# Second attention's values and residual tokens in longer runs in DRAM, the first expert's weights issued earlier and split within the router's tail

## The chip, the cores and the metric

The kernel runs on one core of one Trainium2 chip. The metric is the device time in microseconds (us) of one execution. TensorE (PE) multiplies, VectorE (DVE), ScalarE (ACT) and GpSimd (POOL) do the elementwise work, SyncE (SP) only issues transfers (DMAs). Each engine runs its own program in its own order and waits for others at semaphores. DRAM is the chip's memory, SBUF the memory on the core, of 128 partitions, and PSUM the store into which TensorE writes.

## The reference, cut to what matters

Two layers over 4 batches of 1024 tokens with 256 channels, in float32. Each half of a layer adds to its input and is normed.

```python
x = layernorm(x + attention0(x))      # 16 heads of 16, normed and rotated q and k, softmax
x = layernorm(x + ffn0(x))            # down(silu(gate(x)) * up(x)), 768 hidden
x = layernorm(x + attention1(x))      # 8 heads of 32, causal, below
x = layernorm(x + experts(x))         # 16 experts, below

# attention1
scores = q @ k.T / sqrt(32) + head_scale * outer(q[:3] @ dir, k[:3] @ dir)
out = softmax(where(causal, scores, -inf)) @ v @ w_out.T

# experts: 1 zero, 1 copy, 2 constant, 12 with two matrices; capacity 512 tokens each
xn = rmsnorm(x) * norm_weight
gate, expert = top_k(softmax(xn @ router.T + bias), 2)
place = rank of the (token, choice) pair among all pairs of its expert, in order
keep = place < 512                    # later pairs are dropped
h = gelu(slots @ fc1.T + b1);  y = h @ fc2.T + b2      # the 12 experts
out = sum over a token's kept choices of gate * y, / sum of their gates
```

## The kernel before, in words

Work goes by blocks of 512 tokens (BLK, eight of them, two to a batch) and tiles of 128 tokens (P, four to a block). The stages follow one another: projections and attention of the first layer (to about 730 us), its output and its feed-forward part (phase_ffn0, to 1140), the second attention with most of the router (phase_layer1, to 1558), the router's tail (to 1635), twelve experts (to 1930), and the combination.

**What phase_ffn0 leaves in DRAM.** It computes x2, the tokens after the first layer, and from them the queries, keys and values of the second attention. ScalarE copies the values out of PSUM into vaug (L1403), per tile of tokens and head 32 columns, beside a column of ones that is set once (L1236), 64 in all (VS1). A block's values are stored by L1416, one row of 512 columns (2 KB) to a token. A block of x2 is stored by SyncE with L1214, one row of 256 columns (1 KB) to a token.

**The second attention.** A group is two heads of one batch; there are 16 groups, four to a batch. Each is worked off in 12 ticks (ROUNDS); T counts them, group g has ticks 12 g to 12 g + 11. In each tick PE multiplies keys by queries for a coming group's row maxima (L2667, L2672), for the scores (L2715) and probabilities by values (L2694). DVE takes the maxima (L2852), ACT the exponentials (L2812), POOL masks the diagonal (L2767). Once per group the maxima are turned by PE (L2678) and copied out by ACT (L2796).

SyncE's program sets when data come and go. Per group it issues in this order: the sums of the group before, second half (totals L1767, sums L1772), the load of its shares, first half (L1792), the store of its shares, second half (L1779), the sums of this group's first half, the rows of maxima (L2607), the load of shares of the group before, second half, then queries and keys of the group three further on (six transfers, L1545) and its values (L1551), and the store of this group's shares, first half. A share is one over the sum of exponentials, per head and token; it goes through DRAM so that it comes back spread over the partitions. Values of a group are read by load_values1 as 1024 rows of 128 columns.

**The router.** The class Routing weaves the router into the attention. Its units are the batches 0, 1 and 2 and the two blocks of batch 3; unit u starts at tick ORIGINS[u], and its steps stand at fixed ticks after that. WEIGH: DVE multiplies the sums by the shares (L1918). PROJECT: PE multiplies them by the output weights (L1828). STATS: DVE adds the projection to x2, which POOL loads in load_tokens (L1799), and takes the norm's statistics (L1931, L1925). TURN, LOGITS: PE transposes the tokens and multiplies them by the router's weights (L1840, L1852). After CHOICE, DVE picks two experts to a token and counts (to L2025), e_carry holds the counts so far (L2028). RANKS: PE adds the counts up (L1859 to L1863), and DVE makes slots of these (L2033 to L2060). SCATTER: POOL writes each tile's tokens to their experts' slots in DRAM by indirect transfers (L2085). In the tail, LAST_PE, LAST_DVE and the like gather the steps of the last two units at given ticks. FILLS are products of constants by which PE stays busy ahead of a step (L1813).

**The first expert's weights.** Routing holds its sums in the buffers of the first expert's weight matrices, w1 and w2, and its shares in the latter, so the matrices can come only when these are free: batch 2 was the last to use the buffers of expert 0. After the last shares SyncE waits for that (wait_weights_free, L1801) and issues load_up and load_down (L2108 to L2115), each a matrix and a bias. The rows of the first matrix are 4 KB, those of the second 1 KB. Each matrix is split by DVE into a high part (L2342) and the remainder (L2346), as expert 0 multiplies in three passes; for the first expert that is done after all of the router's steps on DVE, and before it takes the low halves of the expert's tokens (L2393). PE makes 50 warm-up products (L2242) when the first high part is there, waits for the expert's tokens (L2176), turns them (L2206), makes 8 more and starts (L2220, then L2235).

## Time and profile before

| | us |
|---|---|
| median of three runs | 1958.49 |
| the three runs | 1954.55, 1958.49, 1962.91 |
| profiled execution | 1964.34 |
| its span in the trace | 1962.6 |

| engine | busy us in the span | share |
|---|---|---|
| PE | 1808.0 | 92% |
| DVE | 1430.5 | 73% |
| ACT | 1124.7 | 57% |
| POOL | 518.7 | 26% |

The profile is of one execution. An engine is busy while it executes an instruction; waits, and the issue of transfers, do not count. The mean granted clock of TensorE was 0.949 of full speed. Where a view names a tile such as d_kst, it is the program's name of a buffer, with a letter for the stage ahead of it: d and x_k, x_q, x_v belong to the second attention, e to the router, w to the experts' weights, f to the experts.

### The profile page before, as it was taken

The page shows a single profiled execution, that of the slowest core. Times are in us where ns is not written, and L with a number is a line of the kernel's source. Part 1 is how long each engine was busy: PE and PEld are TensorE (multiplying, and loading weights), DVE is VectorE, ACT ScalarE, POOL GpSimd, SP SyncE. Part 2 cuts the span into 40 slices and gives each one's busy share as a digit, 9 for nine tenths or more (in the row PEclk, how much of TensorE's full clock was granted, in tenths as well). Part 3 has the DMA queues.
Part 4 walks back from the last instruction along what each step waited for, and adds up shares of the span by engine and source line. Part 5 has one row for each costly group of instructions (what it writes and reads, how often), then busy time and mean ns, then how long its engine had stood idle before and what let it go on. Part 6 is the DMA issues. An engine that isn't in the chain of part 4 may idle for free. (4 is left out here: it accounts for less than half of the span.)

```text
span 1962.6 us, 34781 instructions
## 1 busy us (share of the span) xinstructions
PE 1808.0 (92%) x12676; PEld 1179.1 (60%) x12676; DVE 1430.5 (73%) x2812; ACT 1124.7 (57%) x2228; POOL 518.7 (26%) x662
## 2 busy tenths in 40 slices
PE   8979999999999999799999889999999858899992
PEld 4545444444444444588888755555655547899992
DVE  7869999999999997367776465566666354666663
ACT  4635888888888888423223224455555423555554
POOL 5750000332000001222331122124333433244441
PEclk9976999999999999899999969999999979999996
DMA  4883734654354302114543365556663344456645
GB/s 166 291 241 45 118 82 89 145 140 128 56 82 78 64 16 85 41 44 147 159 125 118 135 175 129 122 117 159 142 149 85 93 140 118 126 142 151 154 91 184
DMA packets 164340, 238.98 MB, mean 122 GB/s; under 512 B 25689, under 2 KB 102010, under 8 KB 164192
## 3 DMA queue, kind: packets, MB, share of 16 engines
q1 hardware_dynamic: 130864, 171.48, 36.4%
q0 software_dynamic: 17216, 34.10, 7.0%
q10 hardware_dynamic: 16112, 31.46, 4.5%
q8 instruction: 89, 1.46, 0.3%
q14 instruction: 59, 0.48, 0.1%
HBM read 136.97 MB, written 96.60 MB: 119 GB/s over the span
## 5 line engine op out<-in xcount | busy, mean ns | idle before, releaser
L989 DVE TENSOR_REDUCE b_mx<-b_PM 128x1 f32<-128x512 f32 x1024 | 621.7, 682 | 22.9 <-PE b_PM L843 22.4
L965 ACT ACTIVATE b_probs<-b_PS 128x512 f32<-128x512 f32 x1000 | 523.9, 606 | 70.6 <-PE b_PS L897 55.3
L843 PE MATMUL b_PM<-b_kst,b_qst 48*128 48x512 f32 x888 | 281.2, 431 | 0.0
L2812 ACT ACTIVATE d_probs<-d_PS 128x512 f32<-128x512 f32 (+3 forms) x384 | 166.8, 496 | 188.4 <-PE d_PS L2715 178.8
L2852 DVE TENSOR_REDUCE d_mx<-d_PM 128x2 f32<-128x1024 f32 (+1 forms) x192 | 180.4, 951 | 114.1 <-PE d_PM L2667 58.9
L897 PE MATMUL b_PS<-b_qst,b_kst 50*128 50x512 f32 x744 | 256.8, 436 | 3.7 <-issue 1.5
L897 PEld LDWEIGHTS b_PS<-b_qst,b_kst 50*128 50x128 f32 x744 | 120.5, 184 | 164.9 <-ACT b_probs L965 147.3
L2767 POOL TENSOR_SCALAR_AFFINE_SELECT d_probs<-d_probs 128x128 f32<-128x128 f32 x256 | 75.6, 308 | 273.8 <-ACT d_probs L2812 269.1
L869 PE MATMUL b_PO<-b_probs,x_v 128*32 128x384 f32 (+2 forms) x2048 | 145.2, 390 | 0.0
L843 PEld LDWEIGHTS b_PM<-b_kst,b_qst 48*128 48x128 f32 x888 | 141.9, 184 | 5.4
L869 PE MATMUL b_PO<-b_probs,b_vst 128*32 128x384 f32 (+3 forms) x1960 | 143.0, 397 | 1.0 <-ACT b_probs L965 0.9
L785 POOL CAST b_mhalves<-b_maxima 128x16 fp32r<-128x16 f32 x32 | 6.3, 198 | 508.5 <-DVE b_maxima L998 508.5
L2403 DVE TENSOR_TENSOR f_h_low<-f_h,f_h_high 128x512 fp32r<-128x512 f32 x96 | 66.5, 693 | 78.7 <-ACT f_h_high L2290 78.7
L2304 POOL DMA_INDIRECT sums<-f_y,f_to x48 | 91.9, 1915 | 105.2 <-ACT f_y L2264 86.3
L1251 POOL TENSOR_TENSOR c_hT<-c_hidden,c_hT 128x512 fp32r<-128x512 f32 x48 | 64.8, 1350 | 207.3 <-DVE c_hT L1491 207.3
L2715 PE MATMUL d_PS<-d_qst,d_kst 98*128 98x512 f32 (+3 forms) x288 | 108.0, 392 | 9.2 <-ACT d_probs L2812 3.9
L843 PE MATMUL b_PM<-x_k,x_q 48*128 48x512 f32 x291 | 108.0, 508 | 6.8 <-DVEq L981 6.5
L2667 PE MATMUL d_PM<-d_kst,d_qst 96*128 96x512 f32 (+3 forms) x288 | 101.9, 371 | 2.4 <-DVE d_mx L2852 2.4
L897 PE MATMUL b_PS<-x_q,x_k 50*128 50x512 f32 x256 | 91.2, 447 | 0.6
L2264 ACT ACTIVATE f_y<-f_y,f_coef 128x256 f32<-128x256 f32 x48 | 24.5, 511 | 108.7 <-DVE f_y L2381 108.7
L2715 PEld LDWEIGHTS d_PS<-d_qst,d_kst 98*128 98x128 f32 x288 | 54.6, 193 | 53.0 <-issue 34.0
L2085 POOL DMA_INDIRECT slots<-e_xn,e_to_slot x64 | 69.7, 1089 | 47.4 <-DVE e_xn L1963 28.5
(302 smaller groups left out, 3771.6 us busy)
## 6 DMA issues: line engine op xcount, KB each, us to landing
halves<-a_parts SPq DMA_DIRECT2D x7, 2048.0 KB, 8.8
qk<-c_halves ACTq DMA_DIRECT2D x7, 2048.0 KB
w_w<-L_ffn_fc1T SPq DMA_DIRECT2D x12, 1024.0 KB
w_w<-L_ffn_fc2T SPq DMA_DIRECT2D x12, 1024.0 KB
b_qst<-halves SPq DMA_DIRECT2D x72, 128.0 KB, 4.4
b_kst<-halves SPq DMA_DIRECT2D x72, 128.0 KB, 7.7
d_qst<-qk SPq DMA_DIRECT2D x36, 256.0 KB, 5.1
d_kst<-qk SPq DMA_DIRECT2D x36, 256.0 KB, 7.4
```

The lines of the kernel that those rows point to most:

```text
L843: mm = pe.matmul(PM[n % MBANKS][:], qst[buf][at, p, first:first + P], kst[buf][at, p, kh * BLK:(kh + 1) * BLK], start=True, stop=True)
L869: mm = pe.matmul(PO[j * VS0:(j + 1) * VS0, cols], vst[g % BUFS][:, kt, j, :], probs[:, (R * G0 + i) % RING, cols], start=(kt == 0 and firs ...
L897: pe.matmul(score_bank(g, s)[:], kst[g % BUFS][at, p, kt * P:(kt + 1) * P], qst[g % BUFS][at, p, half * BLK:(half + 1) * BLK], start=True, ...
L965: act.activation(probs[:, s % RING], score_bank(g, s)[:], ACT.Exp).then_inc(exped, 1)
L989: dve.tensor_reduce(mx[:, half, (r * PAIRS0 + p) * TPH + t, kh:kh + 1], PM[n % MBANKS][:], AX.X, ALU.max)\
L2085: pool.indirect_dma_start(out=d["slots"], out_offset=bass.IndirectOffsetOnAxis(ap=self.to_slot[:, t, c:c + 1].bitcast(U32), axis=0), in_=s ...
L2304: pool.indirect_dma_start(out=d["sums1"], out_offset=bass.IndirectOffsetOnAxis(ap=index.bitcast(U32), axis=0), in_=src, in_offset=None, bo ...
L2667: mm = pe.matmul(PM[n % MTILES][:, j, 0:w], qst[g % BUFS][0:K, j, qt * P:(qt + 1) * P], kst[g % BUFS][0:K, j, kh * BLK:kh * BLK + w], star ...
L2715: pe.matmul(PS[bank(s)][:, 0:w], kst[g % BUFS][0:KM, j, kt * P:(kt + 1) * P], qst[g % BUFS][0:KM, j, q0:q0 + w], start=True, stop=True).th ...
L2767: pool.affine_select(out=near, in_=near, pattern=[[1, P]], compare_op=ALU.is_ge, fill=0.0, base=0, channel_multiplier=-1)\
L2812: act.activation(probs[:, s % RING, 0:w], PS[bank(s)][:, 0:w], ACT.Exp).then_inc(exped, 1)
L2852: dve.tensor_reduce(mx[:, :, qt, kh], PM[n][:, :, 0:keys(qt, kh)], AX.X, ALU.max).then_inc(max_taken[n], 1)
```

## The change

Values of the second attention lie in DRAM by batch, group and partition: a partition's part of a group is one run of 4 KB, and the store of a block writes runs of 2 KB. vaug and ScalarE's copy take the matching order. Residual tokens x2 are stored and loaded with four tokens to a partition, in one run of 4 KB. In Routing, the weighing stands one tick earlier, ranks and scatters one tick later, the last block's weighing on DVE eight ticks earlier in the tail's order, and the last projection has nine fewer filling products. The one wait for free weight buffers becomes two: SyncE issues the first expert's first matrix within group 13 and the second within group 15, each ahead of that group's store of shares. DVE splits the first matrix at the third tick after the attention (cut_first), ahead of the choice of the last units, and the second one after the low halves of the first expert's tokens.

```diff
--- before.py
+++ after.py
@@ -1156,7 +1156,7 @@
         std = a.sb("std", [P, 2, TPK])
         rstd = a.sb("rstd", [P, 2, TPK])
         halves = a.sb("halves", [P, HALVES1, 4, BLK])
-        vaug = a.sb("vaug", [P, 2, TPK, H1, VS1])
+        vaug = a.sb("vaug", [P, 2, HG1, TPK, G1, VS1])
         TR = [a.ps(f"TR{i}", [P, BLK]) for i in range(2)]
         PG = [a.ps(f"PG{i}", [P, BLK]) for i in range(2)]
         PU = [a.ps(f"PU{i}", [P, BLK]) for i in range(2)]
@@ -1211,7 +1211,7 @@
                     n, i, new = now
                     tok = slice(n * BLK, (n + 1) * BLK)
                     sp.wait_ge(S["x2_done"], (n + 1) * TPK)
-                    sp.dma_start(d["x2"][tok, :].rearrange("(t p) c -> p t c", p=P), x2[:, i])\
+                    sp.dma_start(d["x2"][tok, :].rearrange("(p t) c -> p (t c)", p=P), x2[:, i].rearrange("p t c -> p (t c)"))\
                       .then_inc(x2_out[i] if n < BLOCKS - 1 else shared.ffn_stored, 16)
             block_pipeline(sp, step, LAG)
             for k in range(4):
@@ -1233,7 +1233,7 @@
             last.then_inc(vset, 1)
             pool.wait_ge(vset, 1)
             for i in range(2):
-                last = pool.memset(vaug[:, i, :, :, D1:D1 + 1], 1.0)
+                last = pool.memset(vaug[:, i].rearrange("p g t j c -> p (g t j) c")[:, :, D1:D1 + 1], 1.0)
             last.then_inc(prep, 1)
             def step(b, h):
@@ -1400,7 +1400,8 @@
                         act.wait_ge(prep, PREP)
                     for t in range(TPK):
                         act.wait_ge(S["v_ready"], n * TPK + t + 1)
-                        act.activation(vaug[:, i, t, :, 0:D1], PO[t % 2][:, 0:DIM].rearrange("p (h c) -> p h c", h=H1),
+                        act.activation(vaug[:, i, :, t, :, 0:D1],
+                                       PO[t % 2][:, 0:DIM].rearrange("p (g j c) -> p g j c", g=HG1, j=G1),
                                        ACT.Copy).then_inc(S["v_copied"], 1)
                 if now := lagged(b, h, 0):
                     n, i, new = now
@@ -1413,8 +1414,8 @@
                     n, i, new = now
                     tok = slice(n * BLK, (n + 1) * BLK)
                     act.wait_ge(S["v_copied"], (n + 1) * TPK)
-                    act.dma_start(d["v1"][tok, :].rearrange("(t p) c -> p t c", p=P),
-                                  vaug[:, i].rearrange("p t h c -> p t (h c)"))\
+                    act.dma_start(values1(d, n // HPS)[:, :, i].rearrange("g p c -> p g c"),
+                                  vaug[:, i].rearrange("p g t j c -> p g (t j c)"))\
                        .then_inc(v_out[i] if n < BLOCKS - 1 else shared.ffn_stored, 16)
                     if n < BLOCKS - 1:
@@ -1545,10 +1546,15 @@
             sp.dma_start(stack[s * D1:(s + 1) * D1].bitcast(F32), rows.rearrange("(j p) n -> p j n", p=D1)).then_inc(arrived, 16)
+def values1(d, b):
+
+
+    return d["v1"][b * SEQ:(b + 1) * SEQ, :].rearrange("(g p i) c -> g p i c", g=HG1, p=P)
+
+
 def load_values1(sp, d, g, v, arrived):
-    hg, tok = g % HG1, slice(g // HG1 * SEQ, (g // HG1 + 1) * SEQ)
-    src = d["v1"][tok, hg * G1 * VS1:(hg + 1) * G1 * VS1].rearrange("(t p) c -> p t c", p=P)
-    sp.dma_start(v[:].rearrange("p t j c -> p t (j c)"), src).then_inc(arrived, 16)
+    src = values1(d, g // HG1)[g % HG1]
+    sp.dma_start(v[:].rearrange("p t j c -> p (t j c)"), src.rearrange("p i c -> p (i c)")).then_inc(arrived, 16)
 E_COPY, E_CONST, E_MLP = 1, 2, 4
@@ -1591,8 +1597,8 @@
     UNITS = [(0, TPB), (TPB, TPB), (2 * TPB, TPB), (3 * TPB, TPK), (3 * TPB + TPK, TPK)]
     ORIGINS = [48, 96, 144, 185]
     STEPS = 20
-    TICKS = 62
-    WEIGH, WEIGH_LAST = (8, 12), (1,)
+    TICKS = 63
+    WEIGH, WEIGH_LAST = (7, 11), (1,)
     PROJECT = (10, 14)
     STATS = (11, 15)
     AGGR = (16, 17)
@@ -1602,15 +1608,15 @@
     SEND_COPY = 24
     LOGITS = (27, 28, 29, 30)
     CHOICE = LOGITS[-1]
-    EXPS, RANKS = 33, 42
-    SCATTER = 46
+    EXPS, RANKS = 33, 43
+    SCATTER = 47
     BEHIND = SCATTER - SEND_COPY
     LAST_PE = {11: (10,), 31: (24,), 32: (CHOICE,), RANKS + 1: (RANKS,)}
     LAST_ACT = {24: (20,), 25: (22,), 26: (23,), 33: (24,), EXPS + BEHIND: (EXPS,)}
-    LAST_DVE = {20: (1, 2), 23: (10, 11, 12, 16, 18, 19), 24: (21,)}
+    LAST_DVE = {12: (1, 2), 23: (10, 11, 12, 16, 18, 19), 24: (21,)}
     LAST_DVE.update(zip(range(SCATTER, SCATTER + BEHIND), zip(range(SEND_COPY, SCATTER))))
     LAST_POOL = dict(zip(range(SCATTER + BEHIND, SCATTER + BEHIND + 2 * TPK), zip(range(SCATTER, SCATTER + 2 * TPK))))
-    FILLS = {("project", 6): 26, ("project", 7): 24, ("logits", 3, 0): 5, ("turn", 7): 8, ("logits", 4, 0): 5}
+    FILLS = {("project", 6): 26, ("project", 7): 15, ("logits", 3, 0): 5, ("turn", 7): 8, ("logits", 4, 0): 5}
     LEAD = TPB // 2
     SCAN_AT = [LEAD, LEAD, LEAD, LEAD, 2 * LEAD + TPB]
@@ -1796,12 +1802,15 @@
             pool.wait_ge(self.x3_done, b * TPB)
         for i in range(HPS):
             tok = slice(b * SEQ + i * BLK, b * SEQ + (i + 1) * BLK)
-            pool.dma_start(self.x2[:, i], d["x2"][tok, :].rearrange("(t p) c -> p t c", p=P)).then_inc(self.x2_in[i], 16)
-
-    def wait_weights_free(self, sp, b):
+            pool.dma_start(self.x2[:, i].rearrange("p t c -> p (t c)"),
+                           d["x2"][tok, :].rearrange("(p t) c -> p (t c)", p=P)).then_inc(self.x2_in[i], 16)
+
+    def wait_sums_free(self, sp, b):
         sp.wait_ge(self.projected, (b + 1) * HPS)
+
+    def wait_shares_free(self, sp, b):
         sp.wait_ge(self.logits_ready, self.parts_through(b if b + 1 < BATCH else len(self.UNITS) - 1))
@@ -2333,6 +2342,14 @@
             if n == 0:
                 add_plain(0)
+    def cut_first(dve):
+
+
+        dve.wait_ge(weights.w1_in[0], 32)
+        dve.tensor_copy(w1_high[:], w1[:, 0]).then_inc(w1_cut, 1)
+        dve.wait_ge(w1_cut, 1)
+        dve.tensor_tensor(w1_low[:], w1[:, 0], w1_high[:].bitcast(F32), ALU.subtract).then_inc(w1_done, 1)
+
     def vector(dve):
         def cut_weights(w, high, low, arrived, times, cut, done, n):
@@ -2384,13 +2401,13 @@
             n = s * 2 + i
             cuts = (cut_weights(w1[:, i], w1_high[:], w1_low[:], weights.w1_in[i], (s + 1) * 32, w1_cut, w1_done, n)
                     + cut_weights(w2[:, i], w2_high[:, i], w2_low[:, i], weights.w2_in[i], (s + 1) * 32, w2_cut, w2_done, n))
-            if is_first(s, i):
-
-                for cut in cuts:
-                    cut()
             for c in range(CD):
                 dve.wait_ge(x_high, n * CD + c + 1)
                 dve.tensor_tensor(xT[:, 1, c], TR[c][:], xT[:, 0, c].bitcast(F32), ALU.subtract).then_inc(x_low, 1)
+            if is_first(s, i):
+
+                for cut in cuts[2:]:
+                    cut()
             for t in range(ST):
                 if not is_first(s, i):
                     cuts[t]()
@@ -2407,7 +2424,7 @@
         for t in range(ST):
             sums(MLPS - 1, (MLPS - 1) % 2, t)
-    return sync, tensor, scalar, gpsimd, vector, over.end
+    return sync, tensor, scalar, gpsimd, vector, cut_first, over.end
 def combine(nc, ctx, d, tokens, end):
@@ -2581,7 +2598,7 @@
         route = Routing(nc, ctx, const, weights, tokens, PM, max_taken, entry)
         banks = ([PM[0][:, c] for c in range(CD)], [PM[1][:, 0], PM[1][:, 1], PS[0][:], PS[1][:]],
                  [PS[2][:, 0:DIM], PO[:, 0:DIM]])
-        experts_sp, experts_pe, experts_act, experts_pool, experts_dve, end = experts(nc, ctx, d, keep, weights, tokens, banks)
+        experts_sp, experts_pe, experts_act, experts_pool, experts_dve, cut_first, end = experts(nc, ctx, d, keep, weights, tokens, banks)
         combine_sp, combine_act, combine_dve = combine(nc, ctx, d, tokens, end)
         block = ctx.enter_context(nc.Block())
@@ -2631,18 +2648,22 @@
                         sp.wait_ge(pv_done, g * ROUNDS + RING // G1)
                     load(g + BUFS - 1)
+                if g == GROUPS - 3:
+                    route.wait_sums_free(sp, BATCH - 2)
+                    weights.load_up(sp, d, bass.ds(0, 1), 0)
+                if g == GROUPS - 1:
+                    route.wait_shares_free(sp, BATCH - 2)
+                    weights.load_down(sp, d, bass.ds(0, 1), 0)
                 route.store_shares(sp, d, g, 0)
             route.load_shares(sp, d, GROUPS - 1, 0)
             sums(GROUPS - 1, 1)
             route.store_shares(sp, d, GROUPS - 1, 1)
             route.load_shares(sp, d, GROUPS - 1, 1)
-            route.wait_weights_free(sp, BATCH - 2)
-            weights.load_up(sp, d, bass.ds(0, 1), 0)
-            weights.load_down(sp, d, bass.ds(0, 1), 0)
             for n in range((BATCH - 1) * HPS, BLOCKS):
                 sp.wait_ge(route.x3_done, (n + 1) * TPK)
                 tokens.store(sp, d, n, tokens.last_x3_out)
-            route.wait_weights_free(sp, BATCH - 1)
+            route.wait_sums_free(sp, BATCH - 1)
+            route.wait_shares_free(sp, BATCH - 1)
             weights.load_up(sp, d, bass.ds(1, 1), 1)
             weights.load_down(sp, d, bass.ds(1, 1), 1)
             sp.wait_ge(route.scattered, 16 * TOP_K * TILES)
@@ -2880,6 +2901,8 @@
                     route.invert_totals(dve, g, 0)
                 if 0 < g <= GROUPS and i == (LATE_TOTALS[1] if g < GROUPS else 2):
                     route.invert_totals(dve, g - 1, 1)
+                if T == GROUPS * ROUNDS + 2:
+                    cut_first(dve)
                 for u, k in Routing.at(T, Routing.LAST_DVE):
                     route.choose(dve, u, k)
             experts_dve(dve)
```

## Rows read from the trace of the kernel before

**Rows 1.** Windows by stage: PE, PEld, DVE, ACT, POOL busy us; clock; DMA share; GB/s.

```profile
850.00:1140.00 290.00, 273.37 (x1629) 238.72 (x1627) 191.82 (x419) 78.24 (x139) 68.64 (x47) 0.99 0.42 134
1140.00:1558.00 418.00, 387.90 (x2053) 229.99 (x2053) 249.63 (x550) 208.32 (x477) 130.19 (x317) 0.94 0.55 126
1558.00:1635.00 77.00, 47.24 (x276) 40.87 (x276) 32.87 (x131) 12.22 (x21) 34.73 (x31) 0.82 0.38 121
```

**Rows 2.** Waits of PE and DVE in the attention: total, times, longest, us.

```profile
PE d_PS L2715 <- DMA d_kst<-qk: 3.6, 2, 2.7
PE d_PS L2715 <- DMA x_k<-qk: 2.6, 1, 2.6
PE d_PM L1859 <- DVE e_carry L2028: 4.3, 2, 2.1
PE d_PM L1828 <- DVE w_w L1918: 4.3, 3, 1.5
PE d_PM L2667 <- DVE d_mx L2852: 3.9, 14, 0.7
...
DVE w_w L1918 <- DMA w_w<-shares: 1.0, 2, 0.7
```

**Rows 3.** Windows behind PE's pauses and beside the weights' loads.

```profile
1241.00:1247.00 6.00, 5.86 (x23) 3.25 (x24) 1.31 (x3) 2.82 (x6) 0.00 (x0) 0.72 0.20 46
1344.00:1350.00 6.00, 5.93 (x25) 3.22 (x26) 2.09 (x9) 2.15 (x5) 0.02 (x1) 0.72 0.17 46
1446.00:1455.00 9.00, 7.94 (x28) 4.03 (x28) 3.67 (x14) 2.79 (x7) 0.46 (x2) 0.62 0.18 48
...
1575.00:1580.00 5.00, 1.68 (x6) 1.33 (x6) 0.00 (x0) 0.00 (x0) 1.97 (x2) 0.50 0.93 330
1601.00:1611.00 10.00, 0.58 (x6) 0.36 (x5) 8.31 (x51) 1.74 (x3) 4.17 (x4) 0.63 0.76 249
```

**Rows 4.** Timeline of SyncE's issues in the attention: start, us, operation.

```profile
1195.64 0.55 SPq L1779 DMA_DIRECT2D shares<-e_totals  x1
1196.31 1.17 SPq L1767 DMA_DIRECT2D e_totals<-d_outT  x2
...
1204.68 5.01 SPq L1779 DMA_DIRECT2D shares<-e_totals  x1
1209.80 8.10 SPq L1767 DMA_DIRECT2D e_totals<-d_outT  x2
```

**Rows 5.** Chain of waits, 1080 to 1270: start, us, what.

```profile
1252.48 11.03 DMA d_kst<-qk
```

**Rows 6.** Line L1551, the loads of values.

```profile
DMA to landing us min/median/max: 3.9/12.2/17.2
```

**Rows 7.** Timeline of SyncE at the tail's start.

```profile
1559.48 0.52 SPq L1792 DMA_DIRECT2D w_w<-shares  x1
...
1567.97 0.56 SPq L1792 DMA_DIRECT2D w_w<-shares  x1
1568.63 0.40 SPq L2108 DMA_DIRECT2D w_w<-L_ffn_fc1T  x1
...
1571.65 3.18 SPq L2115 DMA_DIRECT2D w_b<-L_ffn_fc_bias  x1
```

**Rows 8.** Timeline of DVE and PE in the tail.

```profile
1564.86 0.69 DVE L1918 TENSOR_TENSOR w_w<-w_w 128x512 f32<-128x512 f32 x1 [9.91 <-issue]
...
1580.46 1.22 DVE L1931 TENSOR_TENSOR e_x<-e_x,d_PM 128x1024 f32<-128x1024 f32 x1 [14.24 <-remote]
...
1586.02 3.62 PE L1828 MATMUL d_PM<-e_wout,w_w 128*128 128x256 f32 x16
```

**Rows 9.** Timeline of POOL and DVE at the last scatters.

```profile
1619.74 2.75 POOL L2085 DMA_INDIRECT slots<-e_xn,e_to_slot  x1 [0.30 <-issue]
1622.80 0.98 POOL L2085 DMA_INDIRECT slots<-e_xn,e_to_slot  x1 [0.30 <-issue]
...
1619.35 2.29 DVE L2346 TENSOR_TENSOR f_w_low<-w_w,f_w_high 128x2048 fp32r<-128x2048 f32 x1
```

## The prediction, made before the change was run

> **What bounds the kernel now.** I read the table of windows by stage first, because the change touches only some of them. The second attention (1140 to 1558) is TensorE's: PE is busy 387.9 of 418 us, DVE 249.6 [rows 1]. What can be won there is PE's missing 30 us and the stretches in which its clock is not full. In the router's tail (1558 to 1635) PE is busy 47 of 77 us and no engine is full [rows 1]: that stage is a chain of waits. In the feed-forward stage ahead of both, PE is busy 273 of 290 us [rows 1], and what the change does to its stores has to get past that. The change leaves the twelve experts' products alone, so their length stands.
>
> Second came the waits of PE in the attention, for which of its pauses the change can reach: 3.6 + 2.6 us for late keys (d_kst twice, x_k once), 4.3 us in 2 for e_carry, 4.3 us in 3 for the weighed shares w_w [rows 2]. Third, the clock behind these pauses. After two of the three late keys (1217 and 1241, alike) and after both waits for e_carry it is below full: 0.72 in 1241:1247, 0.72 in 1344:1350, 0.62 in 1446:1455 [rows 3], a mixture of the two levels 1.2 and 2.4 GHz. So a 2 us pause of PE costs nearly twice its length. Last, SyncE's queue and the chain, for why the keys are late: a share store that takes 0.55 us when nothing is ahead of it takes 5.01 us at 1204.68, right after the values of a group were issued, and the pair of stores of totals, 1.17 us at 1196.31, has an 8.10 us pair at 1209.80 [rows 4]. There is one more such episode, somewhat shorter, after the next group's values. The following keys stand behind these on the same queue; in the chain one load of keys then takes 11.03 us to land, until 1263.5, and ends a wait of PE [rows 5].
>
> **The change part by part.** All sums are against the profiled execution: span 1962.6 us, execution 1964.34 us. The median of the three runs is 5.85 us lower, and I take this off at the end.
>
> *a. Values in 4 KB runs.* A group's values go from 1024 runs of 512 B to 128 of 4 KB. What bounds this from above are the waits for keys, 6.2 us, and the clock after two of them: 0.28 of 5.86 busy us = 1.6 each, 3.2 [rows 2, 3]; together 9.4 us. From below it is 0: the bytes are the same, and a loss I have no mechanism for. Values land in 3.9 us at best, 12.2 in the median [rows 6]. If bytes were the trouble, the best case would be slow too; what differs is how many descriptors stand in the queue. SyncE blocks exactly one instruction after the values' issue, so I take the number of descriptors for the cause, and 7 of the 9.4 us: later groups still compete with the residual tokens' loads, which now have 128 runs too. What is late next is the maxima on DVE, which PE follows with little slack.
> In a sentence that the sum does without: the Trainium skill, "DMA: Bandwidth & Descriptors", section Specifications, has 512 B as the smallest transfer that runs at line rate. By that rule the old runs were long enough and the values would gain nothing, 1937 instead of 1930. The blocked issue [rows 4] speaks for the count of descriptors instead; the result by the rule is rival 2.
>
> *b. Ranks one tick later.* Two waits of PE for e_carry, 4.3 us [rows 2], and the clock after them: 0.28 x 5.93 = 1.7 and 0.38 x 7.94 = 3.0 us [rows 3]; 9.0 in all. In the trace e_carry is ready before PE would come to the later slot, where a group's turn and a run of value products stand ahead. I take 8, one residue of up to 0.5 us at each place; the ends are 0 and 9.0. Scatters move with the ranks by one tick; behind them lie idle stretches of GpSimd, so I price that at nothing; if it reached the end it would be one tick, 1.7 us.
>
> *c. Weighing one tick earlier.* PE waits 4.3 us in 3 for DVE's w_w [rows 2]; no clock is lost behind these, as PE has other short products around. I take 3.5. The condition is that the shares have landed: DVE already waits 1.0 us in 2 for them [rows 2]. If they came as late as now, DVE would wait up to a tick, 1.7 us, more in each of three batches, and the maxima behind it on DVE would hold PE: the lower end is -5, the upper 4.3. Part a brings the shares' stores forward as well, which is why I take a value near the upper end.
>
> *d. The first expert's weights out of the tail.* Before, both are issued from 1568.63, right after the last shares [rows 7]. DVE waits 14.24 us ("remote") until 1580.46, and 1575:1580 moves 330 GB/s at 0.93 of the engines [rows 3, 8]: everything else, the engines' own instructions it seems, stands behind 2.2 MB. Then come filling products on PE, and project 7 runs from 1586.02 for 3.62 us to 1589.64 [rows 8]. After: the last shares are loaded at 1567.97 [rows 7] and land 5.38 us later (as 1559.48 to 1564.86 [rows 7, 8]), 1573.35; two weighings of 0.69 [rows 8], project 7 3.62: 1578.4. The second half of the weights now lies ahead of the shares' stores of the last group: 1024 runs of 1 KB, as many as the values had. Its own issues are 1.5 us, and the bias behind it blocked for 3.18 us before [rows 7]; together 4.7 at most, if the stores take that block over, 1.5 at least. So 1579.9 to 1583.1, a gain of 6.5 to 9.7. I take 7, near the lower one, since the block is what the row shows. Ends: 0, and 9.7. The first half, two groups earlier, lies beside PE's work, at nothing. Each half has a wait on SyncE ahead of it, for the projections and the logits of batch 2. Both lie some 10 us or more before the place of the issue, so I price the waits at nothing; behind them stand only the shares' stores of the same group, as no keys are left to load. The fewer fills of project 7 cost nothing, since they stand where PE waits.
> *DVE's first split* moves into the stretch in which DVE waited 14 us: a cast and a subtraction of 2.29 us [rows 9], under 4.6 us together, beside project 6 on PE (about 3.6). It comes before the choice for batch 3, and is covered as long as the shares for block 7 are what ends last; without that cover it costs up to 4.6.
>
> *e. Scatters of the last blocks.* These take 0.98 us each, but three of the sixteen take 1.59, 2.44 and 2.75 beside DVE's four splits (the last stands in the rows) [rows 9]: 0.61 + 1.46 + 1.77 = 3.84 us on the chain scatter, landing, expert 0's tokens, first product. With the splits gone from there I take 3.5 (0 to 3.84). The fifty warm-up products start earlier by as much, so the idle time ahead of expert 0 and its clock stay. The second matrix is split behind the tokens' low halves, while PE multiplies by the first one; its 3.6 us would end about 1 us ahead of the first low half of the hidden values, so nothing, and 1 to 2 us if that is missed.
> Again beside the sum: the Trainium skill, "SBUF — State Buffer", section "Who interferes with whom", says that casts in a two-port mode lock GpSimd out, and infers that a tensor_tensor does not stall descriptor generation. By that only the two casts, about 2.1 of the 3.84 us, would return. But the 2.75 us scatter at 1619.74 lies within a TENSOR_TENSOR alone (1619.35, 2.29 us) [rows 9]; here the row decides.
>
> *f. Residual tokens in 4 KB runs, the values' four-dimensional copy.* The stores lie under PE's 94% in the feed-forward stage [rows 1], the copies on ACT, which has slack there. Nothing; at most 2 either way if the copy were a tenth longer and uncovered.
>
> Sum: 7 + 8 + 3.5 + 7 + 3.5 = 29. 1964.34 - 29 = 1935.3, and by the median 1958.49 - 29 = 1929.5, rounded to **1930**.
>
> **The rivals.**
> 1. *The second matrix takes the shares' place.* It stands on SyncE's queue ahead of the last group's stores, and the tail's chain goes through these. If they wait out the whole transfer and its queue, as the stores behind the values do now (5.0 + 8.1 us [rows 4]), the gain of d is gone: 22 us saved, 1958.5 - 22 = 1936.5. For it: as many runs as the values' load. Against it: in the tail, with twice the bytes in flight, the block was 3.18 us [rows 7].
> 2. *Longer runs bring nothing.* Keys stay as late as before, a = 0, half of c goes with it: 8 + 1.8 + 7 + 3.5 = 20.3, 1938.2. For it: the store of values keeps its 512 runs and the keys' own descriptors are unchanged.
> 3. *Other engines take the gain back.* PE's pauses in the attention close and open again at DVE's maxima, on which PE waits 3.9 us in 14 already [rows 2]; a, b and c bring 0, and d half: 7 us, 1951.5.
> 4. *Slower: two bursts in place of one.* One mechanism: a burst of weights holds the engines from its issue to its end, whatever its size. Before, that was 1568.63 to 1580.46, 11.8 us, in a stage where PE had little to do [rows 7, 8]. If each of the two bursts, now inside the attention, stops PE as long, and the clock falls after it (1.7 us each, as after the first wait for e_carry), that is 27 us, against b and e at 12.8: 14.2 slower, 1972.7. It decides from 6.4 us per burst. Against it: in 1601:1611 the second expert's weights come in and DVE is busy 8.31 of 10 us [rows 3].
>
> **How the numbers follow.** Forecast 0.48; rival 1 0.20; rival 2 0.16; rival 3 0.09; rival 4 0.07. The forecast's own range: with all upper ends (9.4 + 9.0 + 4.3 + 9.7 + 3.8 = 36.2) 1922, and with two of the terms halved about 1938. The range that holds 8 in 10 takes in rivals 1 and 2 with a lost term beside them and some of what f may give: 1918 to 1949. A measurement of this kernel tells some 0.5%, 9.8 us, from no change: faster means under 1948.7. Rivals 1 and 2 are on that side with the forecast: faster 0.84; rival 3 within: 0.09; rival 4: slower 0.07.
>
> **What would show it.** a: no wait of PE on d_kst or x_k over 0.5 us, share stores at 0.6 us behind the values' issue, and a full clock at 1217 and 1241 in the table of windows. b: no wait of PE on e_carry in batches 1 and 2. c: w_w gone from PE's waits, and nothing new on shares over 1 us in DVE's. d: project 7 ends 8 us earlier against the attention's end, with no "remote" wait on DVE. e: all sixteen last scatters at 0.98 us. Wrong would be: a pause of PE just after either weight load (rival 4), share stores of several us behind the second one (rival 1), unchanged waits on keys (rival 2), or DVE's maxima gaining in PE's waits what the others lose (rival 3).

## The result, and the profile after

The changed kernel takes 1948.82 us in the median of 20 runs (1940.71 to 1956.99), the kernel before 1955.39 in the median of 20 (1947.97 to 1962.91). The ratio is 0.9964, with an interval of 0.9950 to 0.9979: about 7 us faster, where 29 were forecast (1930). In a later series of 12 runs it was 0.9976 (0.9958 to 0.9995). The profiled executions differ by more, 1964.34 against 1945.72 us; but the first lies 9 us above its kernel's median and the second 3 us below. Much of the prediction's sum was read from that first one. The median of three runs that the forecast starts from, 1958.49, lies 3 us above that of the 20 as well.

The waits in the attention of the changed kernel, PE's and then DVE's, answer to [rows 2]:

```profile
PE d_PS L2736 <- DMA d_kst<-qk: 7.1, 5, 2.6
PE d_PM L1837 <- DVE d_mx L2873: 4.9, 6, 1.0
PE d_PM L2688 <- DVE d_mx L2873: 4.0, 13, 0.7
PE d_PS L2736 <- DMA x_k<-qk: 1.7, 1, 1.7
...
DVE w_w L1927 <- DMA w_w<-d_outT: 7.8, 2, 3.9
DVE w_w L1927 <- DMA w_w<-shares: 4.5, 2, 4.2
```

The waits on e_carry and on w_w are gone. But those on keys are 8.8 us in 6 instead of 6.2 in 3, and the projection (L1837, formerly L1828), which waited 4.3 us for w_w, now waits 4.9 us for DVE's maxima. DVE in turn, which waited 1.0 us for shares, waits 12.3 us for sums and shares: a tick earlier neither has landed.

SyncE's issues and the chain around the first late keys answer to [rows 4] and [rows 5]. The timeline:

```profile
1202.12 0.43 SPq L1557 DMA_DIRECT2D x_v<-v  x1
1202.59 0.57 SPq L1785 DMA_DIRECT2D shares<-e_totals  x1
1207.18 2.65 SPq L1773 DMA_DIRECT2D e_totals<-d_outT  x2
```

and the chain of waits:

```profile
1208.90 9.50 DMA e_totals<-d_outT
1218.66 5.07 DMA shares<-e_totals
1226.70 10.32 DMA d_kst<-qk
```

The store of shares right behind the values' issue (1202.59) takes 0.57 us and not 5.01, so the block that the prediction read as the cause is gone from this place. It is not gone from the queue: SyncE is still held at stores of totals, which come next. The line of these stores, before and after, with the shortest, median and longest issue in ns:

```profile
L1767 SPq DMA_DIRECT2D e_totals<-d_outT x64: 517/597/7460, 1175.2 to 1560.7; - x64
L1773 SPq DMA_DIRECT2D e_totals<-d_outT x64: 517/596/5004, 1173.1 to 1557.3; - x64
```

In this execution the totals issued at 1207.18 then take until 1218.4 to land (9.50 us in the chain, from the end of the first one's issue), the shares another 5.07, and only then come the next keys, which take 10.32 us.

In the tail, rows that answer to [rows 7 to 9], of SyncE, DVE, PE and GpSimd:

```profile
1545.50 0.43 SPq L2122 DMA_DIRECT2D w_w<-L_ffn_fc2T  x1
1546.60 0.56 SPq L1785 DMA_DIRECT2D shares<-e_totals  x1
1556.15 0.54 SPq L1798 DMA_DIRECT2D w_w<-shares  x1
1561.62 1.29 DVE L1927 TENSOR_TENSOR w_w<-w_w 128x512 f32<-128x512 f32 x2 [14.88 <-DMA w_w<-shares]
1562.97 6.01 PE L1837 MATMUL d_PM<-e_wout,w_w 128*128 128x256 f32 x16 [7.98 <-DVE w_w L1927]
1573.01 3.72 PE L1837 MATMUL d_PM<-e_wout,w_w 128*128 128x256 f32 x16 [0.67 <-DVE w_w L1927]
1603.46 0.98 POOL L2094 DMA_INDIRECT slots<-e_xn,e_to_slot  x1 [0.30 <-issue]
```

The second matrix is issued at 1545.50, ahead of the store of shares at 1546.60. That store's landing releases the load at 1556.15, 9.55 us later. Before, the load of the same pair stood at 1559.48 [rows 7], 4.76 us behind the store:

```profile
1554.72 0.56 SPq L1779 DMA_DIRECT2D shares<-e_totals  x1
```

DVE waits 14.88 us for these shares. PE waits 7.98 us behind its fills, and its clock falls (granted 0.61 in 1563:1569, a mixture of the levels 1.2 and 2.4 GHz): project 6 takes 6.01 us where the same 16 products (project 7) take 3.72 ten us later. The last sixteen scatters all take 0.98 to 1.21 us.

### The profile page after: what moved, and what is told of

Its sections match the earlier page's. It is cut to its first block and busy times, and to the rows that moved or that the text cites. A ratio compares the mean times of both kernels' runs of the same rounds, so it can differ in the third digit from the quotient of the medians.

```text
span 1944.0 us, 34744 instructions
## 1 busy us (share of the span) xinstructions
PE 1796.7 (92%) x12658; PEld 1171.2 (60%) x12658; DVE 1428.2 (73%) x2812; ACT 1123.7 (58%) x2228; POOL 514.8 (26%) x662
## 5 line engine op out<-in xcount | busy, mean ns | idle before, releaser
L2788 POOL TENSOR_SCALAR_AFFINE_SELECT d_probs<-d_probs 128x128 f32<-128x128 f32 x256 | 74.4, 303 | 269.1 <-ACT d_probs L2833 264.4
L1270 PE MATMUL c_PG<-c_x1T,u_w_gate 128*128 128x512 f32 x288 | 76.8, 403 | 5.5 <-DVE c_hidden L1490 4.1
```

## Where the executions stand

The same kernel's executions spread over 15 us, so a single profile is a draw. The table gives, for each kernel run, the timed ratio to the kernel before, and of its one profile three lengths, worked out from the timelines: the attention (from the first product for row maxima to the end of the last product of values), from there to the end of project 7, and from the same point to expert 0's first product. From there on all of them take 321 to 322 us. The last column is PE's wait on keys in the attention, in us.

| kernel | ratio (interval) | attention | to project 7 | to expert 0 | keys |
|---|---|---|---|---|---|
| before, first profile | 1 | 418.6 | 31.1 | 81.9 | 6.2 |
| before, again (e7) | - | 423.5 | 23.3 | 74.1 | 4.1 |
| changed | 0.9964 (0.9950 to 0.9979) | 411.5 | 27.7 | 74.0 | 8.8 |
| changed, again (e15) | 0.9976 (0.9958 to 0.9995) | 416.6 | 28.2 | 74.9 | 11.7 |
| e1, before with the layout alone | 0.9997 (0.9977 to 1.0017) | 419.5 | 22.2 | 72.9 | 7.0 |
| e2, before with the ticks alone | 0.9992 (0.9973 to 1.0011) | 415.0 | 25.1 | 75.7 | 11.6 |
| e14, before with early weights alone | 1.0025 (1.0009 to 1.0041) | 418.6 | 26.7 | 77.4 | 4.3 |
| e13, changed, old layout | 0.9984 (0.9965 to 1.0002) | 423.6 | 27.9 | 74.4 | 11.3 |
| e11, changed, old ticks | 1.0018 (1.0001 to 1.0034) | 422.3 | 31.0 | 77.6 | 4.9 |
| e4, changed, old splits | 0.9996 (0.9975 to 1.0016) | 415.7 | 27.0 | 76.7 | 10.2 |
| e3, changed, second matrix later | 0.9950 (0.9931 to 0.9969) | 414.8 | 21.7 | 68.0 | 10.9 |
| e6, changed, few values | 0.9924 (0.9902 to 0.9945) | 404.3 | 27.4 | 73.8 | 5.3 |
| e10, few values, old ticks | 0.9973 (0.9957 to 0.9989) | 409.8 | 30.4 | 76.6 | 2.0 |
| e9, changed, values by GpSimd | 0.9954 (0.9937 to 0.9970) | 413.6 | 26.1 | 72.1 | 7.9 |
| e12, values by GpSimd and second matrix later | 0.9931 (0.9911 to 0.9950) | 408.3 | 21.4 | 67.4 | 6.7 |
| e5, keys ahead | 1.0543 (1.0517 to 1.0570) | 523.7 | 27.1 | 73.8 | none |
| e8, keys ahead and second matrix later | 1.0540 (1.0511 to 1.0568) | 520.6 | 24.7 | 71.2 | none |

## The experiments

**The stall in the tail (e7).** The kernel before, unchanged.

> The kernel before, unchanged, for a second profile. Theory: the 14 us wait of DVE in the tail (1566 to 1580) was of that one execution. Then from the attention's end to the end of project 7 it is 22 to 25 us, as in the two kernels with the same tail, and not 31. Rival: it belongs to the kernel, and is 31 us again.

Timelines of SyncE, DVE and PE in this second execution of the kernel before:

```profile
1572.94 0.40 SPq L2108 DMA_DIRECT2D w_w<-L_ffn_fc1T  x1
1574.40 4.91 SPq L2115 DMA_DIRECT2D w_b<-L_ffn_fc_bias  x1
1575.78 1.22 DVE L1931 TENSOR_TENSOR e_x<-e_x,d_PM 128x1024 f32<-128x1024 f32 x1 [5.58 <-PE d_PM L1828]
1581.08 3.72 PE L1828 MATMUL d_PM<-e_wout,w_w 128*128 128x256 f32 x16
```

and the table of windows beside the weights' load, in the columns of [rows 1]:

```profile
1575.00:1580.00 5.00, 5.00 (x45) 4.92 (x44) 3.94 (x13) 0.17 (x1) 3.78 (x5) 1.00 0.94 291
```

The weights are issued at 1572.94 as ever, after the last shares, and SyncE is held for 4.91 us. But DVE adds project 6 at 1575.78, after waiting 5.58 us for PE itself, and project 7 stands 23.3 us behind the attention. The 14.24 us wait of [rows 8] did not come again, nor in e1 and e2, which have the same weight loads in the tail and where this wait is 3.9 and 3.8 us. The prediction put the stall down to everything else standing behind 2.2 MB of weights. But here the same load keeps the transfer engines as busy (0.94, there 0.93), while PE is busy for all of the 5 us and DVE for 3.94. So the term d was taken from a stall that one of four profiles with these loads shows, and the load alone does not make it. What else held the engines in that one execution was not tried.

**The early weights alone (e14).** The kernel before with

```diff
+                if g == GROUPS - 3:
+                    route.wait_sums_free(sp, BATCH - 2)
+                    weights.load_up(sp, d, bass.ds(0, 1), 0)
+                if g == GROUPS - 1:
+                    route.wait_shares_free(sp, BATCH - 2)
+                    weights.load_down(sp, d, bass.ds(0, 1), 0)
                 route.store_shares(sp, d, g, 0)
...
-            weights.load_up(sp, d, bass.ds(0, 1), 0)
-            weights.load_down(sp, d, bass.ds(0, 1), 0)
```

> The kernel before with the first expert's weights issued within groups 13 and 15, alone (splits, ticks, layout as before). Prediction's step d: 7 us faster. Theory R1 (the stall taken away was one execution's, and the second matrix delays the last shares): from the attention's end to the end of project 7 it is 27 to 31 us instead of 22 to 25, and the time is 4 to 6 us above before.

It is slower, by 0.25% (0.09 to 0.41), about 5 us. Project 7 ends 26.7 us after the attention, a little short of the expected 27 and above the 22 to 25 of the usual draws. SyncE's timeline shows the store of shares in the same place as in the changed kernel:

```profile
1554.41 0.43 SPq L2113 DMA_DIRECT2D w_w<-L_ffn_fc2T  x1
1555.51 0.57 SPq L1779 DMA_DIRECT2D shares<-e_totals  x1
1564.36 0.55 SPq L1792 DMA_DIRECT2D w_w<-shares  x1
```

8.85 us from the store to the load that waits for it, where the two profiles of before have 4.76 and 5.16.

**The second matrix later (e3).** The changed kernel with

```diff
-                if g == GROUPS - 1:
-                    route.wait_shares_free(sp, BATCH - 2)
-                    weights.load_down(sp, d, bass.ds(0, 1), 0)
                 route.store_shares(sp, d, g, 0)
...
                 tokens.store(sp, d, n, tokens.last_x3_out)
+            route.wait_shares_free(sp, BATCH - 2)
+            weights.load_down(sp, d, bass.ds(0, 1), 0)
```

> The changed kernel with the first expert's second matrix issued after the last blocks' stores of x3 instead of ahead of group 15's store of shares. Theory R1 (that transfer holds the store of shares: it landed 9.55 us after its issue against 4.76 before): the store lands in about 4.8 us, project 6 starts about 4.8 us earlier against the attention's end, PE's 8 us wait ahead of it is about 3 us, and the time is 4 to 5 us below the changed kernel. Rival (something else in the tail, as the fewer fills): no difference beyond 1 us.

Timelines of SyncE and PE:

```profile
1551.29 0.56 SPq L1785 DMA_DIRECT2D shares<-e_totals  x1
1556.01 0.52 SPq L1798 DMA_DIRECT2D w_w<-shares  x1
1563.39 5.41 PE L1837 MATMUL d_PM<-e_wout,w_w 128*128 128x256 f32 x16 [2.51 <-DVE w_w L1927]
```

The store at 1551.29 now leads to the load in 4.72 us; PE's wait ahead of project 6 is 2.51 us; project 7 ends 21.7 us after the attention instead of 27.7 or 28.2. This is the mechanism of rival 1. The time is 0.9950 against 0.9964 and 0.9976: 3 to 5 us, in the expected direction, with intervals that overlap. e12 against e9, the same edit, gives 0.23% more; these overlap too. The profiles are clearer than the times: with the second matrix ahead of the store, project 7 ends 26.1 to 31.0 us after the attention in all nine such profiles of the table that have the keys in their old place, and with it behind, 21.4 and 21.7.

**The layout (e1, e13).** e1 is the kernel before with the stores, the loads and vaug of the change alone; e13 is the changed kernel with these undone.

> The kernel before with the long runs for values and residual tokens alone. Theory A (the number of descriptors makes the keys late, as predicted): 7 us faster than before, waits of PE on d_kst and x_k under 0.5 us each. Theory B (the bytes ahead in SyncE's queue make them late, whatever their runs): within 2 us of before; share stores right behind the values' issue are short, but the totals behind them land as late as in the changed kernel (9.5 us), and PE still waits 5 to 9 us in all on keys.

> The changed kernel with values and residual tokens in DRAM as before (runs of 512 B and 1 KB). If the run's length is worth nothing here either: within 2 us of the changed kernel, 1947 to 1951. If the long runs matter once PE's other pauses are gone (with the new ticks keys are what PE waits for): 4 to 7 us above it, and PE's waits on keys 3 us or more above its 8.8.

Alone the layout gives 0.9997. In the changed kernel, undoing it costs 0.08% against the series beside it, where either is uncertain by 0.19%. The block did shorten: the lines of SyncE's stores of shares before, and of shares and totals with the layout alone, with the shortest, median and longest issue in ns:

```profile
L1779 SPq DMA_DIRECT2D shares<-e_totals x32: 551/562/5009, 1184.3 to 1565.7; - x32
```

```profile
L1783 SPq DMA_DIRECT2D shares<-e_totals x32: 551/562/1367, 1187.9 to 1570.1; - x32
L1771 SPq DMA_DIRECT2D e_totals<-d_outT x64: 517/596/3674, 1178.9 to 1564.5; - x64
```

The longest store of shares falls from 5009 to 1367 ns, that of totals from 7460 to 3674. But PE's waits on keys stay (e1's waits of PE):

```profile
PE d_PS L2720 <- DMA d_kst<-qk: 4.9, 3, 2.0
PE d_PS L2720 <- DMA x_k<-qk: 2.1, 1, 2.1
```

7.0 us against 6.2 in the first and 4.1 in the second profile of before. The last column of the table says the same for all pairs. With the old ticks it is 4.1 to 6.2 us with short runs and 4.9 to 7.0 with long ones; with the new ticks 11.3 and 11.6 with short runs and 8.8 to 11.7 with long ones. e13's 11.3 us, 3 us or more above 8.8 as its second theory had it, lie within that spread. So fewer runs shorten the time that SyncE is held, and do not bring the keys earlier. What holds SyncE there, no run shows.

**Fewer bytes (e6).** The changed kernel with

```diff
-                load_values1(sp, d, g, vst[hg], v_in[hg])
+                if g < BUFS:
+                    load_values1(sp, d, g, vst[hg], v_in[hg])
+                else:
+                    sp.dma_start(vst[hg][0:1]..., values1(d, g // HG1)[g % HG1][0:1, 0]).then_inc(v_in[hg], 16)
```

> The changed kernel, but from the fifth group on only one partition's 2 KB of values is loaded instead of 512 KB (the products go on with stale values). Theory B (bytes in the queue): totals land some 2 us sooner behind the keys, PE's waits on keys fall by half or more from 8.8 us, 3 to 5 us less time. Theory A (number of runs, already cut by the change): no more than 1 us. If the keys' own six transfers are what the totals stand behind, the waits in groups 3 and 4 stay while later ones go.

The products use stale values here, so the outputs are wrong and the run serves for its time alone. It is 0.9924, which is 0.40 to 0.52% under the two series of the changed kernel, 8 to 10 us, more than expected. The waits of PE on keys:

```profile
PE d_PS L2739 <- DMA d_kst<-qk: 4.0, 2, 2.0
PE d_PS L2739 <- DMA x_k<-qk: 1.3, 1, 1.3
```

5.3 us against 8.8 and, in the second profile of the changed kernel, 11.7. With the old ticks the same edit leaves 2.0 (e10) of 4.9 (e11). The line of the totals' stores, and the landing of the totals in the changed kernel's first and second profile and then in this one:

```profile
L1773 SPq DMA_DIRECT2D e_totals<-d_outT x64: 517/592/2245, 1172.4 to 1549.1; - x64
```

```profile
DMA to landing us min/median/max: 1.7/2.3/9.5
DMA to landing us min/median/max: 1.7/2.2/4.6
DMA to landing us min/median/max: 1.7/2.1/4.8
```

SyncE is held for 2.25 us at most at a store of totals, where it was 5.00 and 6.27 us in the two profiles of the changed kernel. The longest landing shows nothing: the 9.5 us did not come again in the second profile, which has 4.6 with all the values. Held at the issue or late to land, the chain loses the time either way, and the waits on keys at its end count both. By these and by the time, 512 KB of the 2 MB to a group decide more than 896 of 1024 runs: it is bytes, and not runs, that make the keys late. The Trainium skill, "DMA: Bandwidth & Descriptors", section "Queues, rings and completion order", says that a transfer's semaphore is raised only after every earlier write of that transfer engine. Totals of 2 KB that land in 1.7 us at best and in 9.5 at worst agree with that.

**Values on another queue (e9, e12).** The changed kernel, values from group 4 on by

```diff
+                    if 0 < g < GROUPS - BUFS + 1:
+                        v = g + BUFS - 1
+                        pool.wait_ge(pv_done, g * ROUNDS + RING // G1)
+                        load_values1(pool, d, v, vst[v % BUFS], v_late[v % BUFS])
```

in GpSimd's fifth tick, and PE waits on v_late for them; e12 has e3's edit as well.

> The changed kernel with the values of groups 4 to 15 issued by GpSimd at the fifth tick of a group, on its own queue, instead of by SyncE behind the keys. Theory B (bytes queued ahead of the small transfers make the keys late): most of what leaving the values out gave, 4 to 8 us below the changed kernel; keys' waits under 6 us. Rival (the transfer engines are shared, so the queue makes no difference): within 2 us of the changed kernel. Worse by some us is possible if GpSimd's masks wait behind its issue.

> Values by GpSimd's queue and the second matrix after the stores of x3. By theory B both gains add: 7 to 11 us below the changed kernel, about 1939. If the queue makes no difference: only the 2 to 3 us of the second matrix.

e9 is 0.9954: under both series of the changed kernel by 0.10 and 0.22%, 2 to 4 us, less than was expected of theory B, and not told apart from the rival. PE's waits on keys are 7.9 us, between the 5.3 of few values and the 8.8 and 11.7 of the changed kernel, and not under 6. The longest issue of a store of totals is 2.19 us, as short as with few values. So taking the values out of SyncE's queue frees SyncE, but the keys stay later than with fewer bytes. Queue and tick were changed together here. e12 is 0.9931 (0.9911 to 0.9950), 1937.12 us in the median against 1953.76 of before in the same series. It beats both kernels: its interval lies under the changed kernel's 0.9964 and 0.9976, and touches the first one's only at its end.

**The ticks (e2, e11, e10).** e2 is the kernel before with the four lines below; e11 and e10 are the changed kernel and e6 with these undone.

```diff
-    TICKS = 62
-    WEIGH, WEIGH_LAST = (8, 12), (1,)
+    TICKS = 63
+    WEIGH, WEIGH_LAST = (7, 11), (1,)
...
-    EXPS, RANKS = 33, 42
-    SCATTER = 46
+    EXPS, RANKS = 33, 43
+    SCATTER = 47
```

> The kernel before with the weighing one tick earlier and ranks and scatters one tick later, alone. Theory A (b and c as predicted): 8 to 11 us faster, no wait of PE on e_carry or w_w in the attention. Theory B (the pause only moves): the waits on e_carry and w_w go, but waits of the projection on DVE's maxima come in their place, some 5 us, and the time is 2 to 4 us under before.

> The changed kernel with weighing, ranks and scatters at the ticks of before. If b and c were right: 8 to 11 us above the changed kernel. If late keys or the maxima take the pauses back: 0 to 3 us above it, with PE's waits on keys smaller by 3 to 5 us and those on e_carry and w_w back at 8 to 9 us.

> As the run with few values (one partition's 2 KB of values from the fifth group on, the products go on with stale values), but with weighing, ranks and scatters at the ticks of before. Theory D (the ticks' gain is real and is taken back by late keys): with fewer bytes it shows, 6 to 9 us above the run with the new ticks (1939). Rival (the ticks save only what PE then waits on maxima): 0 to 2 us above it.

Alone the ticks give 0.9992, not told from nothing (up to 5 us faster, up to 2 slower). PE's waits in the attention of e2 say why:

```profile
PE d_PS L2715 <- DMA d_kst<-qk: 9.9, 4, 3.6
PE d_PM L1828 <- DVE d_mx L2852: 3.8, 5, 1.0
PE d_PS L2715 <- DMA x_k<-qk: 1.7, 1, 1.7
```

e_carry and w_w are gone, 8.6 us, and keys take 11.6 instead of 6.2, the maxima 3.8 new. In the changed kernel the same four lines are worth more than I then expected: undoing them costs 0.42 to 0.54%, 8 to 11 us; with few values it costs 0.49%, 9.6 us, as theory D had it. By the table some 3 us of that lie in the tail (77.6 and 76.6 against 73.8 to 74.9 us to expert 0) and the rest in the attention (422.3 against 411.5 and 416.6; 409.8 against 404.3). The 422.3 is of an execution 8 us above e11's median, so that pair alone says little. PE's waits on keys are 4.9 us with the ticks undone and 8.8 and 11.7 with them. Why the tail is 3 us longer with old ticks was not tried. Of e2's own gain in the attention, 4 to 8 us by the profiles, its tail gives some 2 back.

**The splits (e4).** The changed kernel without cut_first and with all four splits ahead of the low halves.

```diff
-                if T == GROUPS * ROUNDS + 2:
-                    cut_first(dve)
...
+            if is_first(s, i):
+                for cut in cuts:
+                    cut()
             for c in range(CD):
...
-            if is_first(s, i):
-                for cut in cuts[2:]:
-                    cut()
```

> The changed kernel with all four splits of the first expert's weights on DVE back behind the router's last step and ahead of the low halves of its tokens. Theory (splits slow the scatters beside them, as predicted): three of the last sixteen scatters take 1.5 to 2.8 us again, expert 0 starts 3.8 us later against the attention's end, the time is 3 to 4 us above the changed kernel. Rival (the landing of the last scatter or the tokens' load sets the start): within 1 us of the changed kernel.

0.9996: 0.20 to 0.32% above the changed kernel, 4 to 6 us for 3.8 expected, with intervals that overlap. The table is sharper: from the end of project 7 to expert 0's first product (the difference of its two columns) it is 49.7 us here, 46.0 to 46.7 in the nine other profiles with the new splits and the old place of the keys, and 50.6 to 50.8 in all five with the old splits. GpSimd's timeline has the three slow scatters again, beside DVE's splits, the last of them DVE's row:

```profile
1604.41 1.59 POOL L2094 DMA_INDIRECT slots<-e_xn,e_to_slot  x1 [0.30 <-issue]
1606.31 2.44 POOL L2094 DMA_INDIRECT slots<-e_xn,e_to_slot  x1 [0.30 <-issue]
1609.05 2.75 POOL L2094 DMA_INDIRECT slots<-e_xn,e_to_slot  x1 [0.30 <-issue]
1608.66 2.29 DVE L2363 TENSOR_TENSOR f_w_low<-w_w,f_w_high 128x2048 fp32r<-128x2048 f32 x1
```

**Keys ahead (e5, e8).** The changed kernel with this order on SyncE; e8 has e3's edit as well.

```diff
                     route.store_shares(sp, d, g - 1, 1)
+                    route.load_shares(sp, d, g - 1, 1)
+                if g + BUFS - 1 < GROUPS:
+                    if g > 0:
+                        sp.wait_ge(pv_done, g * ROUNDS + RING // G1)
+                    load(g + BUFS - 1)
                 sums(g, 0)
                 if g + 1 < GROUPS:
                     rows(g + 1)
-                if g > 0:
-                    route.load_shares(sp, d, g - 1, 1)
-                if g + BUFS - 1 < GROUPS:
...
```

> The changed kernel with SyncE's order in the attention altered: the second half's shares of the group before are loaded, and queries, keys and values of the group three on are issued, ahead of this group's first sums and rows instead of behind them. Theory B (keys are late because SyncE issues them only after a chain of a totals' and a shares' landing, each behind 2 MB of loads): waits of PE on d_kst and x_k fall from 8.8 us to under 2, the attention is 6 to 9 us shorter and the time as much below the changed kernel. Theory A (descriptors): keys' waits stay, since the number of runs is the same; within 2 us of the changed kernel. Theory C (PE's pauses come back on DVE's maxima whatever is taken away): keys' waits go, those on d_mx grow by as much, time within 2 us.

> Both: keys issued ahead, and the second matrix after the stores of x3. If the two gains are independent, 9 to 12 us below the changed kernel, about 1938; if keys were not the limit (theory C), only the 3 us of the late second matrix, about 1946.

Both are some 105 us slower, which none of the theories had. PE's waits in e5:

```profile
PE d_PS L2735 <- DMA d_qst<-d_mrows: 68.7, 9, 10.2
PE d_PS L2735 <- DMA x_q<-d_mrows: 31.1, 3, 11.2
```

Keys are no longer waited for, but the rows of maxima, two small transfers, now stand behind 2 MB of loads, and PE waits 99.8 us in 12 for them. The edit so repeats theory B's point with the most urgent transfer in the wrong place; it says nothing on what early keys would give by themselves. All of the loss lies in the attention (523.7 and 520.6 us).

## Why the prediction was right or wrong, point by point

The forecast had the sign right and the size wrong by more than a factor of four: 29 us were forecast and 7 measured. Three of its five terms failed, a, c and d.

*a, longer runs, 7 us: wrong.* The step that failed is the one from "SyncE blocks exactly one instruction after the values' issue" to "the number of descriptors is the cause". The reading was too narrow already. A little later in the trace of before, behind values issued at 1252.95, the store is quick and the totals are held:

```profile
1253.43 0.57 SPq L1779 DMA_DIRECT2D shares<-e_totals  x1
1257.61 6.37 SPq L1767 DMA_DIRECT2D e_totals<-d_outT  x2
```

With fewer descriptors the holding became shorter, and the keys came as late as before: e1 gains nothing that can be told from zero, and e6 shows that the bytes count. Rival 2 was this case. The rule that the prediction set beside the sum, from the Trainium skill ("DMA: Bandwidth & Descriptors", section Specifications), agrees with e1: runs of 512 B were long enough.

*b, ranks, 8 us: the waits went as said.* Both waits on e_carry are gone. *c, weighing, 3.5 us: the condition failed.* Sums and shares do not land a tick earlier, DVE waits 12.3 us for them (11.0 in the second profile), and PE's 4.3 us on w_w are 4.9 us on the maxima queued behind the weighing (3.5 in the second). I had named that as the lower end and taken a value near the upper. Together b and c bring some 4 to 8 us of the 11.5 in the attention: an estimate from the times of e2, e10 and e11, with the tail's share taken off. The rest goes to keys and maxima, partly in the way of rival 3, which had named the maxima alone. No run took b or c by itself.

*d, the weights, 7 us: wrong in sign, some 5 us slower (e14).* Two terms failed. The base was one execution's: project 7 ends usually 22 to 25 us after the attention, in the profiled execution 31.1. And the store of shares waits out the second matrix, with a delay of 4.8 us where 1.5 to 4.7 had been worked out: that price held at its upper end, and rival 1's mechanism with it. Behind it PE's clock fell as well: project 6 took 6.01 and 6.69 us in the two profiles of the changed kernel, 5.41 in e7 and e3 and 3.72 in e1 and e2, and the sum had no term for that. Against the usual base there was nothing to gain, and only the delay was left.

*e, the scatters, 3.5 us: right.* All of the last sixteen are quick, and e4 takes back 4 to 6 us by its time and 3.0 to 3.7 by the table. The second matrix's splits are hidden as said. The prediction weighed this against an inference of the Trainium skill, "SBUF — State Buffer", section "Who interferes with whom", that a tensor_tensor does not stall descriptor generation; e4's row at 1609.05 is against that. The same section of the Trainium skill says that a DVE instruction with two SBUF inputs contends with a GpSimd instruction that reads SBUF, and the row agrees with that. The scatter does not lie within the subtraction, as the prediction read it: it starts 0.39 us into it and ends 0.85 us after it, in [rows 9] as in e4.

*f, nothing: not told apart from nothing* by e1, within 4 us.

Rival 4 did not come: in 1490:1530, around the load of the first matrix (issued at 1500.52), no wait of PE is over 0.6 us. The rivals were priced one at a time, though they do not exclude each other: 29 less a (7), less c (3.5), less d and what it costs (7 + 5) leaves 6.5, about what was measured. This is bookkeeping and partly luck, as b was never measured alone. A sum of five terms, each from the upper part of what a single execution showed, deserved a chance for several of them failing together.

What stays open: whether longer runs are worth 1 to 3 us, what stalled the engines for 14 us in the one execution, how much of e9 is the queue, and why the ticks are worth 8 to 11 us in the changed kernel and some 2 alone. The fewer fills and the last block's earlier weighing on DVE were not tried alone.

## What to carry to other kernels

Before a wait is priced, see that it is there in a second execution, and set the profiled execution against the median: an execution 9 us above it offers 9 us that no change can win. That holds for a longest landing in a table as well. When a small transfer is late, count the bytes ahead of it and follow the chain to the next landing; a shorter issue is no earlier landing. A transfer that has time goes behind those that a chain waits for: the second matrix after the stores of x3 was better than the place that the change gave it, and nothing behind waited for it (321 us from expert 0's first product on, as everywhere). Against its place before the change it was not tried alone.

## What the runs showed of the hardware that I had not expected

A scatter of GpSimd takes 2.75 us instead of 0.98 beside nothing but a TENSOR_TENSOR of DVE, in e4 as in [rows 9]. The changed kernel shows it too, beside the split that was moved forward, ahead of a wait of 22.94 us of GpSimd for DVE:

```profile
1565.38 2.03 POOL L2094 DMA_INDIRECT slots<-e_xn,e_to_slot  x1 [0.31 <-issue]
1564.26 2.29 DVE L2351 TENSOR_TENSOR f_w_low<-w_w,f_w_high 128x2048 fp32r<-128x2048 f32 x1
```

In all three the scatter ends 0.85 or 0.86 us after the subtraction does. One execution of a kernel held DVE for 14.24 us at a place where three others wait 3.8 to 5.6 us. And 512 KB less to load in a group of some 25 us, with the transfer engines about half busy in the attention [rows 1], gave 8 to 10 us: the mean share of busy time said nothing of what stood in front of a 2 us transfer.
